# Query bias on ScalarE, output bias by an accumulating transfer, small loads on other queues, and new instruction orders in a gated cross-attention and quantised FFN kernel

**Trace summary.** One profiled execution on the slowest core, in us unless ns is written; L12 is line 12 of the kernel. 1 busy time (PEld: TensorE's weight loads), 2 busy tenths in 40 slices (PEclk: granted clock), 3 DMA queues, 4 the chain that ended last, 5 costly groups with the idle time before them and its releaser, 6 DMA issues.

```text
span 223.3 us, 3826 instructions
## 1 busy us (share of the span) xinstructions
PE 177.8 (80%) x1269; PEld 112.0 (50%) x1269; DVE 196.4 (88%) x447; ACT 128.8 (58%) x367; POOL 35.9 (16%) x65
## 2 busy tenths in 40 slices
PE   7544659987298999769999983999997899909743
PEld 2222457544164755546675562565666455505522
DVE  7459696899988999999998999995599999899981
ACT  2201355779999645669836969763398953511200
POOL 7073114243037000202004100000200000300000
PEclk9885556999679999958999999699999999976978
DMA  4994946986861955752330454270042455226673
GB/s 107 253 359 106 226 146 119 188 167 141 143 156 48 155 118 141 115 124 48 109 81 1 93 143 95 48 189 3 0 98 47 94 144 141 47 47 164 144 165 118
DMA packets 62223, 26.99 MB, mean 121 GB/s; under 512 B 48243, under 2 KB 61915, under 8 KB 62203
## 3 DMA queue, kind: packets, MB, share of 16 engines
q1 hardware_dynamic: 58026, 23.45, 43.5%
q0 software_dynamic: 3072, 3.02, 8.8%
q10 hardware_dynamic: 1104, 0.27, 0.5%
HBM read 8.11 MB, written 4.19 MB: 55 GB/s over the span
## 4 chain that ended last, share of the span: by engine, by line
DVE 34%; PE 28%; issue 12%; ACT 9%; DMA 7%; POOL 7%; SPq 2%; DVEq 0%; POOLq 0%; ACTq 0%
DVE h_amax L898 6%; PE fc_ps L526 5%; DVE hqi L916 5%; ACT probs L645 4%; DVE hq L925 4%; DMA proj_rest<-in_L_ffn_b_proj 4%; PE fc_ps L524 3%; PE upper L507 3%; DMA xin<-in_x 2%; DVE neg_max L804 2%; DVE probs L822 2%; DVE xqi L884 2%; POOL rstd L344 2%; PE y_ps L543 2%; PE lower L443 2%
## 5 line engine op out<-in xcount | busy, mean ns | idle before, releaser
L679 ACT ACTIVATE h<-fc_ps 128x512 f32<-128x512 f32 x64 | 38.2, 633 | 27.5 <-PE fc_ps L526 27.2
L543 PE MATMUL y_ps<-wprojT,hqT 128*128 128x256 bf16 x256 | 38.1, 299 | 7.7 <-DMA hqT<-hq 7.7
L916 DVE TENSOR_TENSOR hqi<-h,h_inv 128x1024 int16<-128x1024 f32 x32 | 39.1, 1222 | 0.0
L526 PE MATMUL fc_ps<-wfcT,xqT 128*128 128x512 bf16 x128 | 39.1, 386 | 0.0
L898 DVE TENSOR_REDUCE h_amax<-h 128x32 f32<-128x1024 f32 x32 | 39.0, 1218 | 0.0
L543 PEld LDWEIGHTS y_ps<-wprojT,hqT 128*128 128x128 bf16 x256 | 26.7, 106 | 15.5 <-DMA hqT<-hq 9.8
L524 PE MATMUL fc_ps<-bias,ones_b 96*128 96x512 bf16 x64 | 25.2, 393 | 3.2 <-ACT h L679 3.1
L925 DVE TENSOR_TENSOR hq<-hqi,h_pow 128x1024 bf16<-128x1024 int16 x32 | 22.1, 689 | 0.0
L342 POOL TENSOR_TENSOR ve<-mv,eps 128x4 f32<-128x4 f32 (+1 forms) x9 | 5.5, 611 | 101.6 <-DVE mv L846 101.6
L669 ACT ACTIVATE xn<-xin,shift,rstd 128x256 f32<-128x256 f32 x32 | 16.9, 609 | 5.3 <-DVE shift L852 5.3
L526 PEld LDWEIGHTS fc_ps<-wfcT,xqT 128*128 128x128 bf16 x128 | 12.8, 100 | 12.5 <-issue 1.1
(11 more groups left out here) (137 smaller groups left out, 340.2 us busy)
## 6 DMA issues: line engine op xcount, KB each, us to landing
xin<-in_x SPq DMA_DIRECT2D x8, 256.0 KB, 4.0
xin<-in_x SPq DMA_DIRECT2D x4, 512.0 KB, 4.8
xin<-res_mean POOLq DMA_DIRECT2D x4, 512.0 KB, 6.4
out<-result SPq DMA_DIRECT2D x8, 256.0 KB, 2.4
out<-result SPq DMA_DIRECT2D x4, 512.0 KB, 3.2
wfc_raw<-in_L_ffn_w_fc SPq DMA_DIRECT2D x2, 512.0 KB, 9.4
wproj_raw<-in_L_ffn_w_proj SPq DMA_DIRECT2D x2, 512.0 KB, 11.7
xin<-res_mean POOLq DMA_DIRECT2D x3, 256.0 KB, 4.5
```

What stands on the lines that cost most here:

```text
L526: last = mm(fc_ps[i][:, :], xqT[:, s % 2, KC * t + c, :], wfcT[:, 4 * i:4 * i + 4, c, :], start=False, stop=(c == KC - 1))
L543: last = mm(y, hqT[:, n % TBUF, c, :], wprojT[:, c, :], start=False, stop=(c == HC - 1))
L679: run(h[:, n % HBUF, i * HALF:(i + 1) * HALF].rearrange("p (n w k) -> p n k w", w=BLK, k=PAIR), fc_ps[i][:, :].rearrange("p (n k w) -> p n ...
L916: tt(pairs(hqi[:, n % 2, :]), pairs(h[:, n % HBUF, :]), over_block(h_inv[:, n % HBUF, :]), ALU.mult)\
```

**Old kernel.**

| | before |
|---|---|
| time, median of 3 (range) | 225.57 us (223.94 to 226.43) |
| profiled execution: its own time / span | 225.06 us / 223.3 us |
| VectorE (DVE) busy | 196.4 us, 88% |
| TensorE (PE) busy | 177.8 us, 80% |
| ScalarE (ACT) busy | 128.8 us, 58% |
| GpSimd (POOL) busy | 35.9 us, 16% |
| mean granted TensorE clock | 0.881 of full speed |

**Computes.**

```python
qh = _split_heads(q @ Wq + bq); kh = _split_heads(k @ Wk + bk); vh = _split_heads(v @ Wv + bv)
logits = jnp.einsum('bhqd,bhkd->bhqk', qh, kh) * scale
b = (i >= j - ns + nd)                       # ns = 154 keys, nd = 1024 queries
logits = logits * b - NEG * (1.0 - b)
out = softmax(logits) @ vh                   # heads put together again
x = x + jnp.tanh(g_xattn[0]) * (out @ Wo + bo)       # q = layernorm(x), k = v = ctx

def block_quant(v, m_bits, bk):              # m_bits = 3, bk = 32, along the last axis
    scale = jnp.exp2(jnp.floor(jnp.log2(amax)) - m_bits)
    return jnp.round(vb / scale) * scale
h = block_quant(layernorm(x)) @ block_quant(w_fc).T + b_fc
x = x + jnp.tanh(g_ffn[0]) * (block_quant(gelu(h)) @ block_quant(w_proj).T + b_proj)
```

**Modification.** The query bias leaves TensorE: ScalarE multiplies it once with the mask of the heads and adds it as the bias of the activation that spreads the queries, now one call for each half of the channels and each of four heads. The output bias, already multiplied by its gate, is added to the attention rows by an accumulating transfer on GpSimd's queue, once the normalised rows have been made from them; `att_residual` waits for it. The loads of the FFN's biases and the placing of their parts go from GpSimd's and SyncE's queues to ScalarE's, the load of the output bias to SyncE's, the query bias is loaded by columns. `ones_f` goes. The lists of steps of all five engines are rewritten; of the diff below, the openings of three are kept.

```diff
-    IDLE = 1
+    BLANKS = 5
+    IDLE = 0
...
+            def load_bo():
+                sp.dma_start(bo_rows[:, :], bo[None, :].broadcast_to([P, D])).then_inc(bo_in, 16)
...
-            load_ctx(); load_w(0); load_square(wo_sb, Wo, wo_in); load_x(0); load_w(1); load_w(2); load_w(3)
-            load_x(1); load_other_ctx(); load_square(wk_sb, Wk, wk_in); place_biases(); load_x(6); turn_w(0)
+            load_ctx(); load_bo(); load_w(0); load_square(wo_sb, Wo, wo_in); load_x(0); load_w(1); load_x(1)
+            load_other_ctx(); load_w(2); load_w(3); turn_w(0); load_square(wk_sb, Wk, wk_in); turn_w(1)
...
+            def add_bo(b):
+                pool.wait_ge(gbo_done, 1)
+                pool.wait_ge(rowsn_done, b + 1)
+                pool.dma_start(xin[:, ROWS_TILE[b]:ROWS_TILE[b] + 2, :], gated_bo[:, None, :].broadcast_to([P, 2, D]),
+                               accum_op=ALU.add).then_inc(bo_added[b], 16)
...
-                        mm(q_ps[:, c, :], wq_sb[:, k, c * P:(c + 1) * P], rowsT[:, k, :], start=(k == 0), stop=False)
-                    last = mm(q_ps[:, c, :], bq_row[:, c * P:(c + 1) * P], ones_f[:, :], start=False, stop=True)
+                        last = mm(q_ps[:, c, :], wq_sb[:, k, c * P:(c + 1) * P], rowsT[:, k, :], start=(k == 0),
+                                  stop=(k == KC - 1))
...
-                    mm(wo_ps[:, t, :], ones_f[:, 0:P], bo_rows[0:1, :], start=True, stop=False)
                     for c in range(KC):
                         last = mm(wo_ps[:, t, :], attT[:, b, c, first:first + P], wo_sb[:, c, :],
-                                  start=False, stop=(c == KC - 1))
+                                  start=(c == 0), stop=(c == KC - 1))
...
-            turn_ctx(1); turn_ctx(2); turn_ctx(3); mean_values(1); turn_rows(0); project_k(0); project_mean(1)
-            project_q(0); project_mean(2); fc(0); project_v(0); project_mean(3); fc(1); scores(0, 0); fc(2)
+            turn_ctx(1); turn_ctx(2); turn_ctx(3); mean_values(1); project_mean(1); project_mean(2); fc(0)
+            project_mean(3); fc(1); turn_rows(0); project_q(0); fc(2); project_k(0); fc(3); project_v(0); fc(4)
...
+            def scale_bq():
+                act.wait_ge(masks_done, 1)
+                act.wait_ge(bkv_in, 48)
+                for c in range(KC):
+                    last = run(bq_mask[:, c, :], query_mask[:, :], ACT.Copy, scale=bq_sb[:, c:c + 1])
+                last.then_inc(bq_done, 1)
...
-                for j in range(4):
-                    last = run(qdiag[:, :, :, j, :], q_ps[:, :, :].rearrange("p c (n r) -> p c n r", r=32), ACT.Copy,
-                               scale=query_mask[:, j:j + 1])
+                for c in range(KC):
+                    for j in range(4):
+                        last = run(qdiag[:, c, :, j, :], q_ps[:, c, :].rearrange("p (n r) -> p n r", r=32), ACT.Identity,
+                                   bias=bq_mask[:, c, j:j + 1], scale=query_mask[:, j:j + 1])
...
-            load_wv(); load_columns(); tanh_gates(); copy_ctxT(0); spread_mean(0); copy_ctxT(1); norm_x(0)
+            load_gates(); load_wv(); load_columns(); load_rows(); tanh_gates(); copy_ctxT(0); spread_mean(0)
+            scale_bq(); place_biases(); copy_ctxT(1); copy_ctxT(2); norm_x(0); copy_ctxT(3); spread_mean(1)
...
             def att_residual(b):
                 rows = xin[:, ROWS_TILE[b]:ROWS_TILE[b] + 2, :]
-                dve.wait_ge(rowsn_done, b + 1)
+                dve.wait_ge(bo_added[b], 16)
                 dve.wait_ge(wo_mm, b + 1)
```

More of the change, by code:

```diff
@@ L101, in build @@
         idle = sb("idle", [P, 512], BF16)
-        ones_f = sb("ones_f", [1, ROWS])
         wq_sb, wk_sb, wv_sb, wo_sb = (sb(n, [P, KC, D]) for n in ("wq_sb", "wk_sb", "wv_sb", "wo_sb"))
-        bk_sb, bv_sb = (sb(n, [P, KC]) for n in ("bk_sb", "bv_sb"))
-        bq_row = sb("bq_row", [1, D])
+        bk_sb, bv_sb, bq_sb = (sb(n, [P, KC]) for n in ("bk_sb", "bv_sb", "bq_sb"))
+        bq_mask = sb("bq_mask", [P, KC, 4])
         bo_rows, gated_bo = sb("bo_rows", [P, D]), sb("gated_bo", [P, D])
@@ L173, in build @@
         x_in, ctx_rows_in = sems("x_in", len(SEGS)), sems("ctx_rows_in", 2)
-        wk_in, wq_in, wv_in, wo_in, bkv_in, bq_in, bo_in, gates_in, bias_in = (
-            sem(n) for n in ("wk_in", "wq_in", "wv_in", "wo_in", "bkv_in", "bq_in", "bo_in", "gates_in", "bias_in"))
+        wk_in, wq_in, wv_in, wo_in, bkv_in, bo_in, gates_in, bias_in = (
+            sem(n) for n in ("wk_in", "wq_in", "wv_in", "wo_in", "bkv_in", "bo_in", "gates_in", "bias_in"))
         w_in = sems("w_in", 4)
-        x1_in = sems("x1_in", len(SEGS))
+        x1_in, bo_added = sems("x1_in", len(SEGS)), sems("bo_added", B)
         stored = sems("stored", 2)
@@ L186, in build @@
             sem(n) for n in ("ctxT_tr", "ctxT_sb", "mean_mm", "mean_sb", "resm_mm", "res_done"))
-        a_bn_done, a_mv_done, a_ve_done, a_rstd_done, a_shift_done, rowsn_done, rowsT_tr, rowsT_sb = (
-            sem(n) for n in ("a_bn_done", "a_mv_done", "a_ve_done", "a_rstd_done", "a_shift_done", "rowsn_done", "rowsT_tr",
-                             "rowsT_sb"))
+        a_bn_done, a_mv_done, a_ve_done, a_rstd_done, a_shift_done, rowsn_done, bq_done, rowsT_tr, rowsT_sb = (
+            sem(n) for n in ("a_bn_done", "a_mv_done", "a_ve_done", "a_rstd_done", "a_shift_done", "rowsn_done", "bq_done",
+                             "rowsT_tr", "rowsT_sb"))
         k_mm, kT_sb, v_mm, v_sb, q_mm, qT_sb = (sem(n) for n in ("k_mm", "kT_sb", "v_mm", "v_sb", "q_mm", "qT_sb"))
@@ L192, in build @@
             sem(n) for n in ("score_mm", "max_done", "exp_done", "rden_done", "probs_done", "pT_tr", "pT_sb"))
-        att_mm, att_sb, wo_mm, resa_done = (sem(n) for n in ("att_mm", "att_sb", "wo_mm", "resa_done"))
+        att_mm, den_mm, den_inverted, att_divided, att_sb, wo_mm, resa_done = (
+            sem(n) for n in ("att_mm", "den_mm", "den_inverted", "att_divided", "att_sb", "wo_mm", "resa_done"))
         x1_done, mv_done, ve_done, rstd_done, shift_done, xn_done = (
@@ L234, in load_square @@
                 sp.dma_start(a[:, :, :], source.rearrange("(c p) n -> p c n", p=P)).then_inc(arrived, 16)
[L236 to L241, removed]
             def turn_w(u):
@@ L272, in store @@
                 sp.dma_start(out_tiles[b, :, first:first + k, :], result[:, s % 2, t:t + k, :]).then_inc(stored[s % 2], 16)
-            load_ctx(); load_w(0); load_square(wo_sb, Wo, wo_in); load_x(0); load_w(1); load_w(2); load_w(3)
-            load_x(1); load_other_ctx(); load_square(wk_sb, Wk, wk_in); place_biases(); load_x(6); turn_w(0)
[L276 to L282, removed]
+            load_ctx(); load_bo(); load_w(0); load_square(wo_sb, Wo, wo_in); load_x(0); load_w(1); load_x(1)
+            load_other_ctx(); load_w(2); load_w(3); turn_w(0); load_square(wk_sb, Wk, wk_in); turn_w(1)
+            load_square(wq_sb, Wq, wq_in); load_x(6); turn_x(0); turn_w(2); load_x(2); turn_w(3); load_x(7); turn_x(1)
+            load_x(3); turn_h(0); turn_h(1); load_x(4); turn_h(2); load_x(5); turn_h(3); load_x(10); store(0)
+            turn_x(2); load_x(8); turn_h(4); turn_h(5); turn_h(6); load_x(9); turn_h(7); store(1); turn_x(3)
+            load_x(11); turn_h(8); turn_h(9); turn_x(4); store(2); turn_h(10); turn_h(11); turn_h(12); turn_h(13)
+            turn_h(14); turn_x(5); store(3); store(4); turn_h(15); turn_x(6); turn_h(16); turn_h(17); turn_h(18)
+            turn_h(19); turn_h(20); turn_x(7); store(5); turn_h(21); store(6); turn_h(22); turn_h(23); turn_h(24)
+            turn_h(25); turn_x(8); store(7); turn_h(26); turn_h(27); store(8); turn_h(28); turn_h(29); store(9)
             turn_h(30); turn_h(31); store(10); store(11)
@@ L305, in constants @@
                                         base=DH - 1, pattern=[[DH, 4]], channel_multiplier=-1).then_inc(const_done, 1)
-                for a, value in ((ones_b, 1.0), (ones_f, 1.0), (minus_half, -0.5), (eps, EPS)):
+                for a, value in ((ones_b, 1.0), (minus_half, -0.5), (eps, EPS)):
                     nc.gpsimd.memset(a[:, :], value).then_inc(filled, 1)
[L308 to L314, removed]
+                pool.wait_ge(filled, 7)
             def split_biases():
@@ L353, in add_means @@
                     .then_inc(x1_in[g], 16)
-            constants(); load_rows(); split_biases(); add_means(1); rstd_x(0); att_rstd(0); rstd_x(1); add_means(2)
-            att_rstd(1); add_means(3); rstd_x(2); add_means(4); add_means(5); rstd_x(3); rstd_x(4); att_rstd(2)
-            add_means(8); add_means(9); att_rstd(3); rstd_x(5); rstd_x(6); rstd_x(7); rstd_x(8)
+            constants(); split_biases(); add_means(1); rstd_x(0); rstd_x(1); att_rstd(0); add_means(2); add_bo(0)
+            att_rstd(1); add_means(3); rstd_x(2); add_bo(1); add_means(4); add_means(5); att_rstd(2); rstd_x(3)
+            add_means(8); add_bo(2); add_means(9); rstd_x(4); att_rstd(3); add_bo(3); rstd_x(5); rstd_x(6); rstd_x(7)
```

(117 more changed lines are left out.)

82 lines of the change are left out of this document (1 added, 81 removed).

**Estimate beforehand.** VectorE, busy 88% of the span, was taken to bound the kernel, so only its waits could be gained: 225.6 - 3 (opening) - 1.5 (TensorE's bias products) - 0.5 (term not named in the sum) = 220.6 us, range 214.5 to 227.

**Effect.** New time over old: 1.016, so slower.

The changed kernel takes 228.43 us (median of 18, 226.06 to 230.36) against 224.82 us for the kernel before, measured beside it: a ratio of 1.016, 95% interval 1.0128 to 1.0191, some 3.6 us slower. Predicted were 220.6 us, range 214.5 to 227.

A forecast was written before the change was run, and what follows sets the result against it.

The forecast's parts named there:

- The new orders are worth half a microsecond either way: Rewritten lists of steps on all engines: worth half a microsecond either way on average, with a large spread.
- The rival that the prediction named: VectorE stands for h not ready at ScalarE or a residual awaiting its transfer: four times 1.2 us, 230 us; slower 0.16.
- The moved loads shorten the opening by 3 us: Opening: small loads on other queues let the attention-row load and weights start up to 4 us sooner; 3 us counted.
- TensorE's bias products give 1.5 us: Bias products leave TensorE at the first batch's queries (0.83 us) and last batch's output (0.62 us twice): 1.5 us gain.
- Eight calls for the queries cost 0.5 us a batch: ScalarE spreads each batch's queries in eight calls instead of four (2.1 us): perhaps 0.5 us more each batch, mostly hidden.

**Why the prediction was wrong.**

The main cause: the new lists put a 512 KB accumulating transfer of the residual, on GpSimd's queue, 1.05 us ahead of the transfer that turns x of the third slot on SyncE's queue. The turning took 6.9 us, TensorE stood 3.3 us without its operand, ScalarE came late to h and to the next x, and VectorE waited for ScalarE, 1.5 and 2.3 us, between 72 and 115 us. Holding that one transfer until the turning had landed (then 3.1 us) brought the kernel from a ratio of 1.016 to 0.9972 of the kernel before, that is 4.2 us, a little more than the 3.6 us that were lost. A second, smaller part is the new transfer of the output bias beside the turning of the second slot: holding it alone gave 2.1 us, with that turning at 6.4 us in place of 7.5. Even so it did not land early; another 512 KB accumulating transfer of the residual, issued 1.3 to 1.5 us ahead of it, stayed there in every run with the new lists, and holding that one was not tried. The rest of the miss is gain that did not come: with the old lists all other parts of the change gave 0.3 us in place of the 5 us forecast.

- *The new orders are worth half a microsecond either way.* This step failed. With the lists of the kernel before and all other parts of the change, the kernel took 224.39 us, a ratio of 0.9984 (0.9937 to 1.0031); so the lists cost 1.016 - 0.9984 = 1.8%, 4.0 us, eight times what was set for them. An order of steps was taken as noise, where it also decides when each transfer is issued: the load for the sixth group moved behind a turning of h on SyncE's queue, went out at 56.42 us in place of 49.25, and its accumulating transfer followed at 63.28 us in place of 53.97. The rival that the prediction named, VectorE asking for a block of h that ScalarE has not got, is what the trace shows (6.0 us in four waits, 4.1 of them behind the second slot's turning), at 228.4 us in place of the 230 given to it; its cause was not seen.
- *The moved loads shorten the opening by 3 us.* The size held at first, by another cause: VectorE had done 3.4 us more work at 37 us (29.69 against 26.29) and began on h at 37.7 us in place of 43.1. But the placing of the biases ended later than before, at 21.3 us on ScalarE's queue against 20.4 on SyncE's, and with the loads moved and the lists left as they were VectorE stood at 26.19 us of work. So it was the new lists that gave this head start, as far as these runs tell (the lists without the moved loads were not run), and they lost it by 115 us, where VectorE had done 97.7 us against 100.8.
- *TensorE's bias products give 1.5 us.* Not seen in the time: the products went (TensorE is busy 171.9 us in place of 177.8) and so did VectorE's 3.5 us wait at the residual, but with the old lists the new steps gained 0.3 us, inside the interval. The prediction put the 3.3 us wait at the last batch's residual; the trace has it at the third batch's, at 157 us, and 0.2 us at the last. Where that wait had stood VectorE came ahead of the kernel before (at 185 us by 1.6 us in the changed kernel, by 2.1 with the old lists), and the tail took this back: there VectorE waited 4.8 and 4.4 us for the products of y, in place of 3.0. In the new lists, with the output bias back on TensorE (but one batch's transfer left in) the ratio was 1.026, so there this move is worth about 1%.
- *Eight calls for the queries cost 0.5 us a batch.* Mis-sized: 8 x 0.494 - 4 x 0.529 = 1.8 us (1.4 us by busy time, since calls overlap: 12.5 against 7.1 us for four batches). The sum has a slip here too: the 0.5 us that it takes off as its last term stands in its text only as this cost, which should be added, or as the orders, which go either way. The size hardly mattered: with four calls and the product again the ratio was 1.0125 (1.0074 to 1.0176), not to be told from 1.016. The Trainium skill, "Perfetto Trace Analysis", section "Optimizing Scalar/DVE Operations", says that such operations have a fixed cost each and that larger ones are better where the engine is saturated; the trace agrees with the first, 494 ns for 160 columns against 529 ns for 320.

The mechanism, as far as the runs show it: a transfer on GpSimd's queue can hold up a turning on SyncE's. While the turning and the accumulating transfer ran together, the 16 DMA engines were busy all the time (a share of 1.0 and more in each 2 us from 64 to 72 us; with the transfer held, 0.60 to 0.86 from 64 to 70), and the turning took 6.9 us. Putting the turning ahead of its two neighbours on its own queue, a load and a store, hardly shortened it (6.5 us, ratio 1.0189); moving the transfer on the other queue did. The Trainium skill, "DMA: Bandwidth & Descriptors", section "Issuing engines are not separate DMA queues", says that transfers from all issuing engines run on the same 16 and interleave; the two runs agree with it. Why an accumulating transfer of 512 KB doubles the turning's time, where a load of 512 KB issued 1.3 us behind it leaves it at about 3 us (in the kernel before and in the run with the residual held), was not taken apart: kind, order of issue and size differ together.

**What to carry to other kernels.**

A transposing transfer on the way from one engine to the next is as short as its neighbours on all queues let it be (here 3.1 us against 6.9); when lists are rewritten, read for each one what is issued in the microseconds ahead of it, on GpSimd's queue too. A head start at the front is worth only what the first later hand-over keeps: compare the work done by the bounding engine at several times, not the start of its first step, and to the end of the span: here VectorE was ahead at 46 us, behind at 115, ahead at 185, and the kernel ended later. And a change that moves work and rewrites orders is two changes; one run with the old orders told them apart (0.9984 against 1.016).

**What the runs showed of the hardware.**

While TensorE waited for the late turning of the third slot, its clock was low too. In the changed kernel, by stretches of 2 us (us; busy us and instructions of TensorE, of its weight loads, of VectorE, ScalarE and GpSimd; granted clock, DMA share, GB/s), TensorE does nothing from 68 to 70 us, the granted clock is at 0.50, the lower of its two levels (1.2 GHz), and it is still there when the products have started:

```profile
66.00:68.00 2.00, 1.82 (x8) 1.14 (x8) 2.00 (x7) 2.00 (x14) 0.00 (x0) 0.59 1.31 171
68.00:70.00 2.00, 0.00 (x0) 0.00 (x0) 2.00 (x9) 1.74 (x10) 0.86 (x2) 0.50 1.17 123
70.00:72.00 2.00, 0.75 (x2) 0.28 (x3) 2.00 (x8) 0.00 (x0) 0.15 (x1) 0.50 1.12 294
72.00:74.00 2.00, 2.00 (x6) 0.84 (x5) 1.88 (x8) 1.21 (x1) 0.04 (x1) 0.50 0.04 9
```

With the residual's transfer held the same four stretches read

```profile
66.00:68.00 2.00, 1.30 (x9) 0.88 (x10) 2.00 (x7) 2.00 (x14) 0.00 (x0) 1.00 0.86 184
68.00:70.00 2.00, 1.40 (x7) 0.55 (x6) 1.95 (x10) 2.00 (x12) 1.68 (x2) 1.00 0.60 201
70.00:72.00 2.00, 1.36 (x12) 1.09 (x11) 2.00 (x4) 1.97 (x4) 0.72 (x1) 1.00 1.18 175
72.00:74.00 2.00, 1.97 (x11) 1.08 (x12) 2.00 (x7) 2.00 (x4) 0.00 (x0) 1.00 0.60 86
```

The full clock (2.4 GHz) is granted throughout, and TensorE does 11 matmuls between 72 and 74 us in place of 6. That the late turning brought the clock down is not shown. It fell between 66 and 68 us (0.59), while TensorE still worked on products of the attention (1.82 of the 2 us), and in the 2 us before that TensorE had been busy 0.97 us here and 1.03 us with the transfer held, where the clock stayed up. So part of the 4.2 us that holding the transfer gave can be the turning's 3.8 us, and part the slow products behind it; the runs do not divide the two.
